# Splitting and turning the expert and shared weights during attention and routing instead of in a part of their own

**Trace summary.** How to read it: one execution, slowest core, us unless ns; L and a number is a source line. 1 busy time by engine, 2 the same in 40 slices (tenths; PEclk the granted TensorE clock), 3 DMA queues, 4 the chain that set the end, 5 groups by cost and what they waited for, 6 DMA issues and landing times. The chain is left out here.

```text
span 1727.6 us, 42223 instructions
## 1 busy us (share of the span) xinstructions
PE 1562.9 (90%) x12404; PEld 1072.6 (62%) x12405; DVE 1164.1 (67%) x2643; ACT 1311.9 (76%) x4488; POOL 1144.0 (66%) x1200
## 2 busy tenths in 40 slices
PE   4899999999999999999999965688796999999995
PEld 2566666666666666666666644344455777777753
DVE  4777777787787777778777644556664444457756
ACT  4999999999999999999999933444433666666631
POOL 4989999998999999999999710366570000057546
PEclk8999999999999999999999965789898999999997
DMA  7555444555555555546555466633343433368733
GB/s 176 96 98 107 105 104 104 116 105 102 109 110 100 96 113 111 107 99 116 110 94 106 90 139 149 226 111 134 111 143 102 128 122 127 123 200 242 223 108 116
DMA packets 459871, 214.99 MB, mean 124 GB/s; under 512 B 362844, under 2 KB 450029, under 8 KB 459757
## 3 DMA queue, kind: packets, MB, share of 16 engines
q1 hardware_dynamic: 447469, 179.84, 45.0%
q0 software_dynamic: 12288, 33.57, 6.5%
HBM read 70.73 MB, written 54.53 MB: 73 GB/s over the span
## 5 line engine op out<-in xcount | busy, mean ns | idle before, releaser
L300 POOL TENSOR_TENSOR probs<-probs,inverse 128x512 f32<-128x512 f32 x384 | 464.6, 1215 | 30.2 <-DVE inverse L573 30.0
L411 ACT ACTIVATE probs<-scores,bias 128x128 f32<-128x128 f32 (+1 forms) x1024 | 419.5, 418 | 12.5
L1494 POOL DMA_INDIRECT xt<-expert_results,placeu_all x128 | 125.4, 980 | 297.7 <-DMA expert_results<-e_y 254.4
L567 DVE TENSOR_REDUCE negmax<-scores 128x2 f32<-128x512 f32 (+1 forms) x384 | 251.5, 681 | 7.6 <-PE scores L733 7.4
L560 DVE TENSOR_TENSOR products<-proj,table 128x640 f32<-128x640 f32 x256 | 197.5, 812 | 57.3 <-PE proj L714 57.3
L1072 POOL DMA_INDIRECT token_rows<-rows,placeu x128 | 129.4, 1011 | 157.4 <-DVE placeu L1224 120.7
L281 POOL TENSOR_TENSOR rotated<-products 128x320 f32<-128x320 f32 x256 | 215.2, 862 | 27.2 <-DVE products L560 27.1
L733 PE MATMUL scores<-heads_t 128*128 128x128 f16 (+1 forms) x2048 | 229.1, 247 | 0.0
L288 POOL TENSOR_TENSOR stacked<-rotated,stacked 128x640 f16<-128x640 f32 x128 | 180.8, 1413 | 46.2 <-ACT stacked L396 46.1
L713 PE MATMUL proj<-wq_hi,xn_t 128*128 128x512 f16 x512 | 191.1, 386 | 18.2 <-DVE wkv_lo L549 14.0
L411 ACT ACTIVATION_READ_ACCUMULATOR probs<-scores,bias 128x1 f32 x1024 | 204.1, 199 | 0.0
(11 more groups left out here) (216 smaller groups left out, 3510.9 us busy)
## 6 DMA issues: line engine op xcount, KB each, us to landing
e_x_in<-token_rows SPq DMA_DIRECT2D x160, 128.0 KB
expert_results<-e_y SPq DMA_DIRECT2D x160, 128.0 KB
token_rows<-zeros SPq DMA_DIRECT2D x64, 128.0 KB, 1.9
gu<-_ffn_expert_gate_up_dram SPq DMA_DIRECT2D x16, 352.0 KB
x_in<-in_L_attn_x_dram SPq DMA_DIRECT2D x16, 256.0 KB, 3.0
x_res<-in_L_attn_x_dram SPq DMA_DIRECT2D x16, 256.0 KB, 3.1
x_scratch<-x_out SPq DMA_DIRECT2D x16, 256.0 KB, 2.4
x<-x_scratch SPq DMA_DIRECT2D x8, 512.0 KB, 4.6
```

The lines of the kernel that those rows point to most:

```text
L300: pool.tensor_tensor(pr, pr, inverse[:, u, 0:heads].unsqueeze(2).broadcast_to([P, heads, keys]), ALU.mult).then_inc(s_norm, 1)
L411: last = act.activation(probs[:, u, h * keys:(h + 1) * keys], scores[u % 3][:, h * keys:(h + 1) * keys], ACT.Exp, bias=bias[:, u, h:h + 1] ...
L567: dve.tensor_reduce(negmax[:, u, 0:heads], scores[u % 3][:, :].rearrange("p (h k) -> p h k", k=keys), AX.X, ALU.max, negate=True).then_inc ...
```

**Starting point.**

- median of three runs: 1731.07 us
- the profiled execution's own time: 1729.36 us
- its span in the profile: 1727.6 us
- PE busy over the span: 1562.9 us (90%)
- ACT busy over the span: 1311.9 us (76%)
- DVE busy over the span: 1164.1 us (67%)
- POOL busy over the span: 1144.0 us (66%)
- granted TensorE clock, mean of the span: 0.949
- first load of the weights part issued: 1005.7 us
- first load of routing issued: 1074.5 us

**Computes.**

```python
x = L0_attn_x                                   # 16 x 256 x 256, float32
x = x + attn(layernorm(x), Wq, Wkv, Wo)         # 32 query heads, 8 KV heads, width 64, rotary, causal
x = x + ffn(layernorm(x), gate_w, expert_gate_up, expert_down, shared_gate_up, shared_down, shared_gate_vec)

def _L0_ffn_ref(...):                           # E, K, I, SI = 16, 4, 176, 704; width 256
    x = hidden_states.reshape(-1, H)
    router_logits = x @ gate_w.T
    routing_probs = jax.nn.softmax(router_logits.astype(jnp.float32), axis=-1)
    topk_w, topk_idx = jax.lax.top_k(routing_probs, K)
    topk_w = topk_w / topk_w.sum(axis=-1, keepdims=True)
    combine = (jax.nn.one_hot(topk_idx, E, dtype=x.dtype) * topk_w[..., None]).sum(1)
    shared = _silu_mul(x @ shared_gate_up.T, SI) @ shared_down.T
    shared = shared * jax.nn.sigmoid(x @ shared_gate_vec.T)

    def step(acc, ew):
        w_gu, w_d, cw = ew
        h = _silu_mul(x @ w_gu.T, I)
        return (acc + h @ w_d.T * cw[:, None], None)
```

**Modification.** The weights part (`prepare_weights`) is gone. Gate, up, shared and router weights go through attention in 31 units of two blocks of 128 rows: SyncE loads a unit, ScalarE writes the high part and VectorE the low part from SBUF, and two transposing DMAs put them in their place; one unit per step, from attention's seventh step on. The 16 down matrices take the same way in the first four beats of routing, four in a beat. The order of attention's steps is changed on every engine as well: the low parts of queries and keys move from GpSimd to VectorE, the six biases per step are made by three operations instead of six, the low parts of the probabilities are made in two operations, and several operations change places. Half of the zero fills of the token rows move from the start of routing to attention's second to fifth step. The hidden blocks of an expert become 128 and 48 rows instead of 88 and 88.

```diff
+            def clear_spare(part):
+                if part == 0:
+                    sp.wait_ge(s_raw_clear, 1)
+                n = len(spare_rows) // STEPS
+                for rows in spare_rows[part * n:(part + 1) * n if part < STEPS - 1 else None]:
+                    sp.dma_start(rows, raw[:, 0, 0:1].rearrange("p q d -> p (q d)").bitcast(fp16)).then_inc(s_spare, 16)
+            def load_weights(k):
+                if k == 0:
+                    sp.wait_ge(s_spare, 16 * len(spare_rows))
+                if k >= DEEP:
+                    sp.wait_ge(s_raw_lo, k - DEEP + 1)
+                for where, source in units(raw[:, k % DEEP], k):
+                    sp.dma_start(where, source).then_inc(s_raw[k % DEEP], 16)
+            def turn_weights(k):
+                if k == 0:
+                    sp.wait_ge(s_w_lo, 2 * STEPS + 1)
+                sp.wait_ge(s_raw_lo, k + 1)
+                for q in range(2):
+                    sp.dma_start_transpose(parts_of(k, q), raw_parts[:, k % DEEP, q].rearrange("p s d -> p (s d)"))\
+                        .then_inc(s_raw_t, 16)
...
                     turn_probs(b, p)
+                    if 1 <= b * STEPS + p <= STEPS:
+                        clear_spare(b * STEPS + p - 1)
+                    if 0 <= b * STEPS + p - 8 < UNITS_W:
+                        turn_weights(b * STEPS + p - 8)
+                    if 0 <= b * STEPS + p - 6 < UNITS_W:
+                        load_weights(b * STEPS + p - 6)
                     if is_step(b, p + 1):
...
+            pool.memset(raw[:], 0.0).then_inc(s_raw_clear, 1)
...
-            def low_parts(b, p, t):
-                pool.wait_ge(s_hi, per_step(b, p, TT, t + 1))
-                pool.wait_ge(s_rot, per_step(b, p, 2 * TT, 2 * t + 2))
-                whole = rotated[:, t].rearrange("p (h d) -> p h d", d=DH)
-                pool.tensor_tensor(stacked[:, t, 0:RH, 1], whole, stacked[:, t, 0:RH, 0],
-                                   ALU.subtract).then_inc(s_lo, 1)
...
+            def high_weights(b, p):
+                i = p % DEEP
+                more = 16 if isinstance(b, int) and b * STEPS + p == UNITS_W - 1 else 0
+                act.wait_ge(s_raw[i], per_step(b, 0, 16, (p // DEEP + 1) * 32 + more))
+                if not (isinstance(b, int) and b * STEPS + p < DEEP):
+                    act.wait_ge(s_raw_t, per_step(b, p, 32, 32 - 32 * DEEP))
+                act.activation(raw_parts[:, i, :, 0], raw[:, i], ACT.Copy, scale=W_SCALE).then_inc(s_raw_hi, 1)
             def exps(b, p, u):
                 heads, keys = unit[u][3:]
-                act.wait_ge(s_max, per_step(b, p, UNITS, u + 1))
-                act.activation(bias[:, u, 0:heads], negmax[:, u, 0:heads], ACT.Copy, scale=SOFTMAX_SCALE).then_inc(s_bias, 1)
-                act.wait_ge(s_bias, per_step(b, p, UNITS, u + 1))
+                if u % 2 == 0:
+                    act.wait_ge(s_max, per_step(b, p, UNITS, u + 2))
+                    act.activation(bias[:, u:u + 2, 0:heads], negmax[:, u:u + 2, 0:heads], ACT.Copy,
+                                   scale=SOFTMAX_SCALE).then_inc(s_bias, 1)
+                    act.wait_ge(s_bias, per_step(b, p, UNITS // 2, u // 2 + 1))
...
+            def step(b, p, norm, weights=False):
+                back, zero, one = is_step(b, p - 1), is_step(b, p), is_step(b, p + 1)
+                if one:
+                    copy_values(b, p + 1, 0)
+                if weights:
+                    high_weights(b, p - 8)
+                if one:
+                    high_values(b, p + 1)
                 if zero:
...
+            def low_parts(b, p, t):
+                dve.wait_ge(s_hi, per_step(b, p, TT, t + 1))
+                whole = rotated[:, t].rearrange("p (h d) -> p h d", d=DH)
+                dve.tensor_tensor(stacked[:, t, 0:RH, 1], whole, stacked[:, t, 0:RH, 0],
+                                   ALU.subtract).then_inc(s_lo, 1)
+            def low_weights(b, p):
+                i = p % DEEP
+                dve.wait_ge(s_raw_hi, per_step(b, p, 1, 1))
+                dve.scalar_tensor_tensor(raw_parts[:, i, :, 1], raw[:, i], W_SCALE, raw_parts[:, i, :, 0],
+                                         ALU.mult, ALU.subtract).then_inc(s_raw_lo, 1)
...
-            def low_probs(b, p):
-                dve.wait_ge(s_p_hi, per_step(b, p, KVS, KVS))
-                dve.scalar_tensor_tensor(p_parts[:, :, 1].rearrange("p j g n -> p j (g n)"), probs[:, 0:KVS], P_SCALE,
-                                         p_parts[:, :, 0].rearrange("p j g n -> p j (g n)"), ALU.mult,
+            def low_probs(b, p, u):
+                dve.wait_ge(s_p_hi, per_step(b, p, KVS, u + 1))
+                dve.scalar_tensor_tensor(p_parts[:, u, 1].rearrange("p g n -> p (g n)"), probs[:, u], P_SCALE,
+                                         p_parts[:, u, 0].rearrange("p g n -> p (g n)"), ALU.mult,
                                          ALU.subtract).then_inc(s_p_lo, 1)
...
-            def step(b, p, after, norm, later):
+            def step(b, p, after, norm, later, weights=False):
                 back, zero, one, two = is_step(b, p - 1), is_step(b, p), is_step(b, p + 1), is_step(b, p + 2)
-                if back:
-                    heads_lo(b, p - 1, 1)
                 if zero:
-                    low_probs(b, p)
-                    maxima(b, p, 5)
-                    recips(b, p, 3)
+                    low_probs(b, p, 1)
+                if one:
+                    low_parts(b, p + 1, 1)
                 if two:
                     multiply(b, p + 2, 0)
                 if one:
@@ -632,39 +711,49 @@
                     maxima(b, p + 1, 1)
                 if zero:
                     recips(b, p, 4)
+                    recips(b, p, 5)
                 if later and p == 3:
                     norm_moments(b + 2)
                 if back:
                     add_heads(b, p - 1)
-                if zero:
-                    recips(b, p, 5)
                 if after and p == 2:
                     result_stats(b - 1)
+                if one:
+                    recips(b, p + 1, 0)
                 if norm and p == 1:
                     low_xn(b + 1)
-                if one:
-                    recips(b, p + 1, 0)
                 if two:
+                    low_parts(b, p + 2, 0)
                     multiply(b, p + 2, 1)
                 if one:
                     maxima(b, p + 1, 2)
-                    recips(b, p + 1, 1)
                 if zero:
                     heads_lo(b, p, 0)
                 if one:
                     maxima(b, p + 1, 3)
-                    maxima(b, p + 1, 4)
-                if norm and p == 0:
-                    norm_apply(b + 1)
                 if after and p == 2:
                     result_moments(b - 1)
                 if one:
+                    recips(b, p + 1, 1)
+                if weights:
+                    low_weights(b, p - 7)
+                if norm and p == 0:
+                    norm_apply(b + 1)
+                if one:
+                    low_probs(b, p + 1, 0)
                     recips(b, p + 1, 2)
+                    maxima(b, p + 1, 4)
+                    recips(b, p + 1, 3)
+                    maxima(b, p + 1, 5)
+                if zero:
+                    heads_lo(b, p, 1)
...
             def step(b, p, parity):
                 back, zero, one, two = is_step(b, p - 1), is_step(b, p), is_step(b, p + 1), is_step(b, p + 2)
+                if zero:
+                    score(b, p, 2)
+                if back:
+                    prob_transposes(b, p - 1, 5)
                 if zero:
                     score(b, p, 3)
                     score(b, p, 4)
                 if back:
                     heads_second(b, p - 1)
+                if zero:
+                    score(b, p, 5)
                 if two:
                     project(b, p + 2, 0, parity)
                 if zero:
-                    score(b, p, 5)
+                    prob_transposes(b, p, 2)
+                if one:
+                    score(b, p + 1, 0)
                 if back:
                     out_projection(b, p - 1, 0)
                 if one:
-                    score(b, p + 1, 0)
-                if zero:
-                    prob_transposes(b, p, 2)
-                if one:
                     score(b, p + 1, 1)
+                if back:
+                    out_projection(b, p - 1, 1)
                 if zero:
                     prob_transposes(b, p, 3)
-                if back:
-                    out_projection(b, p - 1, 1)
                 if two:
                     project(b, p + 2, 1, parity)
                 if zero:
+                    heads_first(b, p)
                     prob_transposes(b, p, 4)
-                if one:
-                    score(b, p + 1, 2)
-                if zero:
-                    heads_first(b, p)
-                    prob_transposes(b, p, 5)
...
+        def units(raw, k):
```

(165 more changed lines are left out.)

342 lines of the change are left out of this document (123 added, 219 removed).

**Forecast.** TensorE was taken to set attention's pace, busy for 434.3 of 440 us, ScalarE close behind. The sum was 1731 - 69.5 (weights part) + 15 (attention) + 6 (routing) = 1682 us; 1681 us was predicted, range 1652 to 1718 us.

**Outcome.** New time over old: 1.0846, so slower.

The changed kernel takes 1875.53 us, the median of four runs (1875.09 to 1878.51), beside 1730.34 us for the kernel before: 1.0846 times as long, with a 95% interval of 1.0828 to 1.0865. It is 145 us slower; the prediction was 1681 us, faster.

What follows compares the result with a forecast made beforehand.

Steps and rivals of the forecast that it cites:

- The weights part goes, 69.5 us: Between attention and routing: the separate stretch of weight work, 69.5 us on the path, goes entirely.
- Routing takes the down matrices for 6 us: In routing: 16 splits and new constants on GpSimd add at most about 21 us to engines with gaps; 6 us taken.
- Attention adds 15 us: In attention: the loaded steps cost an estimated 0.5 us each, 15 us in all.
- TensorE's 14.7 us: In attention: TensorE gets no more work, so its 14.7 us a step stay the floor.
- The 0.5 us forecast for a step with weight work: In attention: estimated added time of each loaded step, 0.5 us.
- 13.9 us were forecast for a step with weight work: In attention: VectorE goes from 11.6 to 13.9 us in a loaded step, still under 14.9 us.
- The 0.81 us for a low part: In attention: each VectorE operation of 128x640 that is added takes 0.81 us.
- The way to the other side: In attention: VectorE keeps 3.3 us of waits per step, adding 71 and 51 us, ending about 1783 us; slower 0.09.
- The experts part was taken as unchanged: In the experts part: the forecast sum holds no term for it.

**Why the prediction was wrong.**

**The main cause of the measured outcome.** The changed kernel is 145 us slower mainly for two reasons, and undoing both takes 162 us from it, down to 1713.6 us, 1% below the kernel before. First, SyncE issues 4.2 us of weight turns and loads ahead of the second turn of the heads (the transposing DMA of the projected heads), which TensorE needs next: TensorE stands still for up to 3.3 us a step with "DMA heads_t<-stacked" as the releaser. With the heads' turn put ahead of that work, and nothing taken out, the kernel took 1793.9 us, 81.6 us less. Second, the hidden rows of an expert are cut into 128 and 48 instead of 88 and 88, and TensorE pays about 0.1 us at each change between the two widths, six times in each of 160 tiles. With only the order of four transposes changed, so that there are four changes instead of six, the kernel took 34.7 us less; with 88 and 88 rows the kernel took 1799.0 us, 76.5 us less. Another 49 us of attention's loss and 7 us of the experts part's are left with both undone, and the weights part that is gone gives 69 us back.

**The weights part goes, 69.5 us: right.** The gap between attention's last store and routing's first load fell from 71.3 to 2.5 us, by 68.8 us. (The terms of the sum make 1682.5 us and 1681 was forecast; the 1.5 us between them play no part.)

**Routing takes the down matrices for 6 us: right in kind, less in size.** It grew by 1.6 us, with half of the zero fills gone from it; what each of the two did by itself was not measured.

**Attention adds 15 us: the step that failed.** It was 129 us. The prediction summed the busy time of each engine in a step and compared it with TensorE's 14.7 us. SyncE and the order in its queue were left out of that sum without a reason. SyncE is far from full (some 10 us of issuing in a step of 18), yet the heads' turn stands behind everything listed ahead of it. The diff puts `turn_weights` and `load_weights` behind `turn_probs` and ahead of what follows there, `turn_heads(b, p + 1, 1)`. With the heads' turn put ahead of the weight work the kernel took 81.6 us less, so the order was the larger part of the 129 us. The profile before gave the price of a turn (1.4 us to issue one of the heads), so 4 us of delay against a chain with TensorE 99% busy could have been seen. The zero fills did the same in the four steps that carry them: eight of them hold the queue for 4 to 5.7 us, and those steps took 18.8 us, or 16.0 us with the heads' turn put first.

**What of attention's loss is not the queue's.** With the heads' turn put first, steps with weight work take 16.0 us and the steps behind it 15.4, beside 15.0 before, and attention still ends 48 us later. The 0.5 us forecast for a step with weight work is near the 0.6 us that these cost over the others; that the steps without it would cost another 0.4 us was not in the sum. VectorE's busy time was put too low as well: 13.9 us were forecast for a step with weight work and it was 14.6 us (265 of 290 us, in steps of 16.0). The 0.81 us for a low part came from a multiply that reads PSUM, and the low parts, which read SBUF alone, took 1.01 us in the changed kernel; the low part of the probabilities takes two operations of 1.10 us where it took one of 1.51 us, and that had no term. How much of the 48 us is VectorE's and how much is the changed order was not tried and stays open. In the changed kernel the low parts of the probabilities, which read two operands from SBUF, swing between 0.65 and 1.53 us for the same shape, while the multiply that reads PSUM stays at 0.81 to 0.83. The Trainium skill, SBUF — State Buffer, section Who interferes with whom, says that a VectorE instruction with two SBUF inputs contends with a GpSimd instruction that reads SBUF for a shared pair of ports, and that the one that comes second waits for the whole of the other. The trace fits that, but no run here tells it apart from other reasons.

**The way to the other side: right sign, wrong mechanism.** The prediction's strongest route to slower was that VectorE keeps its 3.3 us of waits a step, with steps of 17.2 and 16.5 us and an end at 1783 us (its own 6 us for routing left out). It adds 122 us to attention, and that this lies near the measured 129 us is luck: with the heads' turn put first the steps are shorter than that (16.0 and 15.4 us), and VectorE waits for about 1.4 us in a step of 16.0. TensorE's long waits in the slow steps were for a DMA.

**The experts part was taken as unchanged: wrong.** The cut into 128 and 48 was named in the description of the change and had no term in the sum, and no reason was given for that. The number of matmuls does stay the same, and the down matmuls stay at 273 to 276 ns each. What grows is the gap between operations: in 200 us of the changed kernel 20.0 us of idle time stand ahead of 152 weight loads of 128x48, 0.13 us for each. With only the order of the four transposes changed to 128, 128, 48, 48 it is 0.05 us for each, and the kernel took 34.7 us less. The Trainium skill, TensorEngine Tiling (Array Packing), section Tiling Modes, states that a change of tiling mode drains TensorE. If a 48-wide operand puts TensorE in another mode than a 128-wide one, the trace agrees, with about 0.1 us for one drain; that a mode is behind it is not shown by a run, only that the change of width is.

**What to carry to other kernels.**

A DMA queue has a place in the order of a step like any engine: write down what its issuer does between two transfers on the critical path, with the issue times from the profile, and put background work behind the transfer that somebody waits for. Busy shares did not show this here: the DMA share was 0.54, and the issuer was busy for some 10 us of 18. And a changed block size needs a term of its own even where the number and the length of the matmuls stay: look for operands whose widths alternate, and group equal widths or cut evenly.

**What the runs showed of the hardware.**

- A change of TensorE between operands 128 and 48 wide cost about 0.11 us where the width is the columns of a transpose (two changes fewer saved 0.22 us a tile). Where it is the rows of a matmul, the two changes within and behind the down matmuls cost about 0.19 us together (0.86 against 0.67 us from start to start). No such cost is seen between 88 and 128: four transposes 88 wide took 0.23 us to the next start and four 128 wide 0.22 us.
- Issuing a transposing DMA held SyncE for a median of 1.27 us for 128x512 fp16 (`gu_all`; 1.26 to 2.23), 1.42 us for 128x1280 (1.28 to 2.90), and 1.84 us for 128x2048 (1.32 to 3.07) in the changed kernel; a plain load of 128 KB held it for some 0.5 us.
- The DMA share was lower while the kernel was slower: 0.54 with the stalls, 0.63 with the same traffic in 16.0 us steps.
- Stalls of TensorE of some 2.5 us a step went with a granted clock of 0.94 (mean of 330 to 700 us), where the steps without them had 0.99 to 1.00. Around the stall of 3.23 us that ended at 505.18 us the clock was 1.00 in the stall and for half a microsecond behind it, then fell to 0.50 from 506.3 to 508.6 us, the lower level (1.2 GHz): a matmul of 128x256 took 0.42 instead of 0.28 us there. It was back at 1.00 from 510.9 us. Behind a stall of 1.66 us in the next step it stayed at 1.00. As an estimate, 0.06 of an 18.3 us step is some 1 us a step that the clock cost on top of the stalls.
